# Four transformer layers on one core: MLP pieces, rotary products and normalizations put in other places of the order

### What does this kernel compute?

```python
h = layernorm(x) * (1 + scale1(c)) + shift1(c)
x = x + softmax(q(h) @ k(h).T * HD ** -0.5) @ v(h) @ Wo + bo        # 16 heads; rope on q and k in layer 1
h = layernorm(x) * (1 + scale2(c)) + shift2(c)
x = x + softmax(q(h) @ k(ctx).T * HD ** -0.5) @ v(ctx) @ Woc + boc
h = layernorm(x) * (1 + scale3(c)) + shift3(c)
x = x + gelu(h @ W1 + b1) @ W2 + b2                                 # layer 2: (a * gelu(gate)) @ W2
```

### Which lines change?

- An MLP whose slot and both neighbors are narrow (`among_narrow`) keeps its normalization slot, but its up-projection comes one slot later, and its up- and down-projection stand in the middle of the slot (ahead of the q and k projections of narrow heads) instead of at its end. Its GELU moves likewise on ScalarE.
- In slots that are not wide, the products with the cosines (VectorE) and the rotary work of GpSimd come at the slot's end, behind residuals, statistics and normalizations. In narrow slots down-projections come ahead of output projections.
- A plain MLP in a wide slot gets an aligned pair of neighboring banks of the ring.
- At the end, item 45 is normalized in slot 126 instead of 129; half of its up-projection is in slot 128 and half in 130 (before: all in 131), its down-projection in 132 (133). Item 46's GELU is in slot 132 (133). The last item is normalized by VectorE.
- The transposes of narrow heads come earlier in slots from 128 on; ScalarE's share of the shift now hangs on where GELUs are; the last two wide slots turn their heads back early; eight idle matmuls at the start are now three.

```diff
+TAIL_NORM = {ITEMS - 3: SLOTS - 2, ITEMS - 2: SLOTS + 2, ITEMS - 1: SLOTS + 5}
+TAIL_UP = {ITEMS - 3: SLOTS, ITEMS - 2: SLOTS + 4, ITEMS - 1: SLOTS + 5}
+TAIL_GELU = {ITEMS - 3: SLOTS + 2, ITEMS - 2: SLOTS + 4, ITEMS - 1: SLOTS + 5}
+TAIL_DOWN = {ITEMS - 3: SLOTS + 4, ITEMS - 2: SLOTS + 6, ITEMS - 1: SLOTS + 6}
+SPLIT = ITEMS - 3
+def mlp_slot(i):
+    return attention_out_slot(i - PAIRS) + (3 if GLU[layer_of(i)] else 2)
+def among_narrow(i):
+    return is_mlp(i) and i not in TAIL_UP and {mlp_slot(i) - 1, mlp_slot(i) + 1} <= set(NARROW_NO)
 def up_slot(i):
-    return TAIL_UP.get(i, attention_out_slot(i - PAIRS) + (3 if GLU[layer_of(i)] else 2))
+    return TAIL_UP.get(i, mlp_slot(i) + among_narrow(i))
 def norm_slot(i):
-    return TAIL_NORM.get(i, up_slot(i)) if is_mlp(i) else FIRST[i] - lead(i) - 1
+    return TAIL_NORM.get(i, mlp_slot(i)) if is_mlp(i) else FIRST[i] - lead(i) - 1
 def shared(n):
-    return n in NARROW_NO and not ups_at(n - 1)
+    return n in NARROW_NO and not gelus_at(n - 1) and n - 2 not in WIDE_NO
 def back_early(n):
-    return n in PLAIN_NO and n + 2 in PLAIN_NO
+    return n in PLAIN_NO
+def results_at(n):
+    early = [i for i in downs_at(n) if among_narrow(i)]
+    late = [i for i in downs_at(n) if i not in early]
+    return early + (late + outs_at(n) if n in NARROW_NO else outs_at(n) + late)
...
+        if n in WIDE_NO and i not in GLU_MLP:
+            at = min((range(r, r + 2) for r in range(RING_AT, BANKS, 2)), key=lambda some: max(free[r] for r in some))
+            for u in range(2):
+                place(("up", i, u), among=(at[u],))
...
 # GpSimd
-                for m in wide_qk_at(n):
-                    if m in ROPE_NO:
-                        rotate(m)
+                if n in WIDE_NO:
+                    rotate_all(n)
...
+                if n not in WIDE_NO:
+                    rotate_all(n)
 # ScalarE
                 for m in wide_qk_at(n):
                     take_qk(m)
+                for i in gelus_at(n):
+                    if among_narrow(i):
+                        gelu(i)
                 for i in narrow_qk_at(n):
                     take_qk8(i)
...
 # VectorE
-                for m in wide_qk_at(n):
-                    if m in ROPE_NO:
-                        multiply_by_cos(m)
+                if n in WIDE_NO:
+                    multiply_all_by_cos(n)
...
+                        if i + PAIRS == ITEMS - 1:
+                            finish_normalize(ITEMS - 1)
...
+                if n not in WIDE_NO:
+                    multiply_all_by_cos(n)
 # TensorE
+                if n >= SLOTS and pair_end(n - 3):
+                    turn_heads8(n - 3)
                 for i in norms_at(n):
                     turn_norm(i)
...
                 for m in wide_qk_at(n):
                     project_qk(m)
+                for i in results_at(n):
+                    if among_narrow(i):
+                        mlp_down(i)
+                for i in ups_at(n):
+                    if among_narrow(i):
+                        mlp_up(i)
                 for i in narrow_qk_at(n):
                     project_qk8(i)
...
-                for i in outs_at(n):
-                    project_out(i)
-                for i in downs_at(n):
-                    mlp_down(i)
+                for i in results_at(n):
+                    if not is_mlp(i):
+                        project_out(i)
+                    elif not among_narrow(i):
+                        mlp_down(i)
+                if up_slot(SPLIT) + 2 == n:
+                    mlp_up(SPLIT, range(F // 2, F))
                 for i in ups_at(n):
-                    mlp_up(i)
+                    if not among_narrow(i):
+                        mlp_up(i, range(F // 2 if i == SPLIT else F))
```

More of the change, by code:

```diff
@@ L205 @@
 LAST, LAST_ITEM = max(QUAD), max(NARROW_ITEMS)
-OUT_ORDER = [i for n in range(START, END) for i in outs_at(n) + downs_at(n)]
+OUT_ORDER = [i for n in range(START, END) for i in results_at(n)]
 OUT_NO = numbered(OUT_ORDER)
 NORM_NO = numbered(list(range(PAIRS)) + [i + PAIRS for n in range(START, END) for i in late_stats_at(n) + [
-    j for j in outs_at(n) + downs_at(n) if stats_slot(j) == n] if i + PAIRS < ITEMS])
+    j for j in results_at(n) if stats_slot(j) == n] if i + PAIRS < ITEMS])
 NORMT_NO = numbered(i for n in range(START, END) for i in early_norms_at(n) + norms_at(n))
@@ L247, in ring_places, with place @@
     pe, act, dve, probs = 0.0, 0.0, 0.0, {}
-    def place(key, banks=1):
+    def place(key, banks=1, among=range(BANKS)):
         nonlocal pe, act, dve
-        at = min((range(r, r + banks) for r in range(BANKS + 1 - banks)), key=lambda some: max(free[r] for r in some))
+        at = min((range(r, r + banks) for r in among if r + banks <= BANKS), key=lambda some: max(free[r] for r in some))
         places[key] = (at, [there[r] for r in at])
@@ L260, in place, with place_up @@
             there[r], free[r] = key, done
+    def place_up(n, i):
+        nonlocal act
+        if n in QUAD:
+            act += TABLES
+        if n in WIDE_NO and i not in GLU_MLP:
+            at = min((range(r, r + 2) for r in range(RING_AT, BANKS, 2)), key=lambda some: max(free[r] for r in some))
+            for u in range(2):
+                place(("up", i, u), among=(at[u],))
+        else:
+            for u in range(F if i in GLU_MLP else 1 if i == SPLIT else 2):
+                place(("up", i, u))
+        if n in QUAD:
+            act += TABLES
     place(("mod", 0))
@@ L303, in ring_places @@
             place(("ctx_proj", CTX_PROJ_AT[n]))
+        if n >= SLOTS and pair_end(n - 3):
+            place(("o8", n - 3))
         for i in norms_at(n):
@@ L310, in ring_places @@
                 dve += 1.4
+        for i in results_at(n):
+            if among_narrow(i):
+                place(("out", i))
+        for i in ups_at(n):
+            if among_narrow(i):
+                place_up(n, i)
         for i in narrow_qk_at(n):
@@ L315, in ring_places @@
                 place(("back", n - 2, half))
-        if pair_end(n - 3):
+        if n < SLOTS and pair_end(n - 3):
             place(("o8", n - 3))
@@ L321, in ring_places @@
             place(("v8", i))
-        for i in outs_at(n) + downs_at(n):
-            place(("out", i))
-        for i in ups_at(n):
[L325 to L330, removed]
+        for i in results_at(n):
+            if not among_narrow(i):
+                place(("out", i))
+        if up_slot(SPLIT) + 2 == n:
+            place(("up", SPLIT, 1))
+        for i in ups_at(n):
+            if not among_narrow(i):
+                place_up(n, i)
     return places
@@ L651, in normalize @@
                 nc.gpsimd.tensor_tensor(rstd[p][:], var_eps[p][:], minus_half[:], ALU.pow).then_inc(rstd_ready, 1)
+                if i == ITEMS - 1:
+                    return
                 pool.wait_ge(rstd_ready, k + 1)
@@ L729, in rotate, with rotate_all @@
                     nc.gpsimd.tensor_tensor(qk[c][:, j, :], by_cos[u][:, j, :], qk[c][:, j, :], op).then_inc(rotated_ready, 1)
+            def rotate_all(n):
+                for m in wide_qk_at(n):
+                    if m in ROPE_NO:
+                        rotate(m)
             def mask_k(i):
@@ L767, in _ @@
                     normalize_ctx(CTX_SCALE_AT[n])
-                for i in late_stats_at(n) + outs_at(n) + downs_at(n):
+                for i in late_stats_at(n) + results_at(n):
                     if i + PAIRS < ITEMS and stats_slot(i) == n:
@@ L951, in _ @@
                 for i in gelus_at(n):
-                    gelu(i)
+                    if not among_narrow(i):
+                        gelu(i)
         @block.vector
@@ L968, in take_stats, with finish_normalize @@
                 last.then_inc(mean_ready, 1)
-            def normalize_first():
-                dve.wait_ge(rstd_ready, 1)
-                nc.vector.scalar_tensor_tensor(out=offset[0][:], in0=mean_var[0][:, :, 0], scalar=-1.0, in1=rstd[0][:],
+            def finish_normalize(i):
+                p, k = i % PAIRS, NORM_NO[i]
+                dve.wait_ge(rstd_ready, k + 1)
+                nc.vector.scalar_tensor_tensor(out=offset[p][:], in0=mean_var[p][:, :, 0], scalar=-1.0, in1=rstd[p][:],
                                                op0=ALU.mult, op1=ALU.mult).then_inc(offset_ready, 1)
-                dve.wait_ge(offset_ready, 1)
+                dve.wait_ge(offset_ready, k + 1)
+                if i >= PAIRS:
+                    dve.wait_ge(normT_ready, NORMT_NO[i - PAIRS] + 1)
                 for b in range(NB):
-                    last = nc.vector.tensor_scalar(normed[0][:, b, :], xs[0][:, b, :], rstd[0][:, b:b + 1],
-                                                   offset[0][:, b:b + 1], ALU.mult, ALU.add)
+                    last = nc.vector.tensor_scalar(normed[p][:, b, :], xs[p][:, b, :], rstd[p][:, b:b + 1],
+                                                   offset[p][:, b:b + 1], ALU.mult, ALU.add)
```

(19 more changed lines are left out.)

### What does the profiler show before the change?

The page is one execution under the profiler, slowest core; times in us unless marked ns, Lnnn a source line. Parts: engine busy times, 40 slices in busy tenths (PEclk is TensorE's granted clock), DMA queues, the critical chain, the costliest instruction groups (busy, mean ns, idle before and its releaser), DMA issues.

```text
span 749.4 us, 24360 instructions
## 1 busy us (share of the span) xinstructions
PE 705.2 (94%) x10134; PEld 582.7 (78%) x10134; DVE 508.0 (68%) x817; ACT 436.1 (58%) x942; POOL 374.1 (50%) x590
## 2 busy tenths in 40 slices
PE   8899989899999999999999999999999978999877
PEld 7777767688788788787888888887888866777666
DVE  4899967587887977777454546455545556889682
ACT  3767676656535535636547455546456456677754
POOL 5467548999999999798111301110111304343322
PEclk9999999999999999999999999999999999999999
DMA  8400300000000030000002000000000000000000
GB/s 316 188 3 3 115 2 1 2 2 2 2 2 2 2 115 2 2 2 2 2 14 102 2 2 2 2 2 2 2 2 2 3 1 2 3 2 3 2 9 22
DMA packets 5676, 17.73 MB, mean 24 GB/s; under 512 B 1473, under 2 KB 3777, under 8 KB 4801
## 3 DMA queue, kind: packets, MB, share of 16 engines
q1 hardware_dynamic: 5568, 16.18, 5.8%
HBM read 15.65 MB, written 0.52 MB: 22 GB/s over the span
## 4 chain that ended last, share of the span: by engine, by line
PE 78%; DVE 13%; POOL 4%; issue 3%; ACT 2%; DMA 0%; POOLq 0%; ACTq 0%; DVEq 0%
PE ps L1229 9%; PE ps L1415 9%; PE ps L1347 8%; PE ps L1348 7%; PE ps L1391 7%; PE ps L1258 7%; DVE top L1022 6%; PE ps L1214 5%; PE ps L1195 5%; PE ps L1204 4%; DVE shifted L1035 4%; PE ps L1281 4%; PE ps L1294 3%; PE ps L1244 3%; PE ps L1372 3%
## 5 line engine op out<-in xcount | busy, mean ns | idle before, releaser
L806 ACT ACTIVATE probsT<-ps 128x512 f32<-128x512 f32 x216 | 121.8, 597 | 238.9 <-PE ps L1258 235.3
L1022 DVE TENSOR_REDUCE top<-ps 128x8 f32<-128x1024 f32 x128 | 156.4, 1222 | 36.5 <-PE ps L1195 26.1
L648 POOL TENSOR_TENSOR var_eps<-mean_var,epsilon 128x2 f32<-128x2 f32 x47 | 9.6, 204 | 280.3 <-DVE mean_var L967 280.3
L1035 DVE TENSOR_TENSOR shifted<-ps,top 128x1024 f32<-128x1024 f32 (+1 forms) x128 | 141.0, 1101 | 4.4
L723 POOL TENSOR_TENSOR qk<-unrotated,small_sb 128x512 f32<-128x512 f32 x64 | 103.3, 1633 | 14.5 <-ACT unrotated L887 14.1
L1229 PEld LDWEIGHTS ps<-v,probsT 128*64 128x64 f32 x2048 | 65.2, 137 | 35.8 <-issue 19.1
L1258 PE MATMUL ps<-small_sb,shifted 64*128 64x64 f32 x2048 | 89.7, 227 | 2.5 <-DVE mod_sum L994 1.4
L1258 PEld LDWEIGHTS ps<-small_sb,shifted 64*128 64x128 f32 x2048 | 75.8, 139 | 14.6 <-issue 4.0
L1114 DVE TENSOR_TENSOR xs<-ps,xs 128x256 f32<-128x256 f32 x48 | 20.2, 421 | 93.3 <-PE ps L1415 67.7
L1347 PE MATMUL ps<-hT,wide_w 128*128 128x256 f32 x256 | 81.6, 400 | 0.2 <-ACT probsT L806 0.2
L729 POOL TENSOR_TENSOR qk<-by_cos,qk 128x512 f32<-128x512 f32 x64 | 81.7, 1297 | 0.0
(11 more groups left out here) (132 smaller groups left out, 1320.1 us busy)
## 6 DMA issues: line engine op xcount, KB each, us to landing
wide_w<-weights_dram SPq DMA_DIRECT2D x4, 2048.0 KB, 9.0
w_sb<-weights_dram SPq DMA_DIRECT2D x3, 512.0 KB, 13.0
wide_w<-mod_w_dram SPq DMA_DIRECT2D x1, 1408.0 KB, 10.0
small_sb<-small_dram SPq DMA_DIRECT2D x1, 1233.5 KB, 7.0
w_sb<-weights_dram SPq DMA_DIRECT2D x4, 256.0 KB, 11.7
w_sb<-weights_dram SPq DMA_DIRECT2D x1, 768.0 KB, 14.4
xs<-x_dram SPq DMA_DIRECT2D x4, 128.0 KB, 3.3
out_dram<-xs SPq DMA_DIRECT2D x4, 128.0 KB, 1.8
```

Source lines behind the costliest of these rows:

```text
L806: nc.scalar.activation(probsT[PROBS_AT[n]][:, :, HALF * half:HALF * half + HALF], ring(("turned", n, half)).rearrange("p (j n) -> p j n", ...
L1022: nc.vector.tensor_reduce(top[k % 2][:].rearrange("p (h b) -> p h b", h=banks), score_blocks(n), AX.X, ALU.max, negate=True).then_inc(top_ ...
L1035: nc.vector.tensor_tensor(shifted[k % 2][:, 0:some * each, :].rearrange("p (h b) m -> p h b m", b=each), score_blocks(n)[:, 0:some], top[k ...
```

### What were the times without the change?

| | |
|---|---|
| median of 3 runs | 751.44 us |
| profiled execution | 751.4 us, span 749.4 us |
| TensorE busy | 705.2 us (94%) |
| VectorE busy | 508.0 us (68%) |
| ScalarE busy | 436.1 us (58%) |
| GpSimd busy | 374.1 us (50%) |
| chain that ended last | PE 78%, DVE 13%, POOL 4%, issue 3%, ACT 2% |

### Faster or slower?

New time over old: 1.0057, so slower.

The changed kernel took 756.37 us (median of 20 runs, 754.42 to 758.41), the kernel before 751.34 us (20 runs): a ratio on record of 1.0057, with a 95% interval of 1.0043 to 1.007. It became slower by 0.6% (0.7% by the medians), where 739 us had been forecast.

What follows compares the result with a forecast made beforehand. It took the change to act where TensorE is not simply full but waits. Terms of 6, 5 and 2.5 us sum to 13.5 us, of which 12.5 us were taken off: 739.0 us, range 732.5 to 747.0.

Steps and rivals of the forecast that it cites:

- 6 us at the narrow MLPs: Slots 25, 29, 100 and 121: up- and down-projection a slot later and mid-slot save about 1.6 us per MLP.
- 5 us where narrow slots give way to rotary ones: Rotary products first in the chain, q and k not held behind a GELU: idle time and most slow clock go, about 5 us.
- 2.5 us at the end: After the last slots: item 45's down-projection leaves the chain and VectorE's last normalization is shorter, together 2.5 us.
- The down-projection that was to leave the chain: At the end: item 45's down-projection, 1.79 us, was to leave the chain ahead of the last up-projection.
- the last normalization on VectorE: At the end: VectorE's shorter normalization of the last item was to save somewhat less than 1 us.
- 5.6 us of excess per MLP: Narrow slots: two slots around an MLP took 5.93 and 5.80 us, 5.6 us over the pace of 3.07 us a slot.
- The slow clock of 0.71: Narrow-to-rotary stretch: TensorE lost 2 us, then ran at clock 0.71; most of it should go, within the 5 us term.
- the two steps that it was to come from: Narrow-to-rotary stretch: rotary products and normalizations first, and q and k no longer held up behind a GELU; about 5 us.
- counted as nothing: Neighboring banks, early back-turns and fewer idle matmuls were each given no gain in the sum.
- The forecast's strongest other side: GELUs with two table loads delay narrow q, k and following slots; rotary products late for wide slots: 755 us; slower-by-over-1% chance 0.05.

### Why was the prediction wrong?

The forecast was 739.0 us, from 6 us at the narrow MLPs, 5 us where narrow slots give way to rotary ones, and 2.5 us at the end. It missed in sign: 756.37 us against 751.34 us.

**The main cause of the slowdown is the end, and there the wait for a bank.** The step that failed took it that a piece of an up-projection in a gap of TensorE costs nothing and takes its down-projection off the chain. The change cuts item 45's up-projection in two; both halves were given the same PSUM bank, and the second waited for the first half's GELU, behind a table load: TensorE was without work for 3.14 us, and the last item's transposes, next in its program order, waited with it. Then the granted clock fell to 0.50, the level of 1.2 GHz, for a good 6 us. The stretch from the last row maximum to the end took 29.09 us in place of 24.08 us. With the two halves in banks that nobody needs, it took 24.67 us, and the kernel 751.5 us; with the end's slots put back, the kernel took 750.61 us, where the kernel before took 751.55 us beside both. With the wait left in and filled with matmuls on zeros, the end took 26.20 us at a full clock, and the kernel 752.57 us. So of the 5.0 us about 2.9 are the clock (29.09 less 26.20), 1.5 the wait (26.20 less 24.67) and 0.6 the rest of the new order (24.67 less 24.08). The page "TensorE: Matmul & The Clock Gate" of the Trainium skill says, in its section "HAM oscillation — how this bites in real kernels", that idle gaps of TensorE put its clock back to half rate, so that one pays for a wait again when it is over; the trace agrees, with 3.14 us idle and 0.50 behind them. Such a wait is not the only thing that goes before a slow clock here: with the end's slots put back, and no wait for a bank, one profiled execution showed 0.50 in two places of the end (25.92 us) and another, with the narrow MLPs put back besides, in none (22.98 us). The share of 2.9 us is what this one pair of executions shows.

The down-projection that was to leave the chain did not: it ran on it, at 2.96 us in place of 1.79 us, behind GELU. The one part of this term that held is the last normalization on VectorE: with item 45 and the narrow MLPs back in their old slots, and the clock full, the end took 22.98 us, 1.1 us less than before, together with the earlier transposes. The forecast had 2.5 us.

**The narrow MLPs gave nothing; the term was 6 us.** The forecast took 5.6 us of excess per MLP against 4 us of matmuls and called the difference a wait that the new place would remove. What failed is that it counted only the two slots around the MLP. Near slot 121 the two slots of 5.86 and 5.80 us became 3.06 and 4.59, but the third went from 3.79 to 7.17: 0.6 us saved in all. Near slot 25 the result comes a slot later, and TensorE waited 2.26 us for the next item's normalization. Two runs that differ in this placement alone show it whole: it costs 1.6 us in slots 25 to 38 and gains 1.0 us in slots 98 to 104 and 0.6 us in 121 to 124, which is zero. Their medians say that it is no gain either: 750.61 us with the placement and 748.34 us without it, with more slow clock in the slower one; whether the placement brings that with it stays open.

GELU's two table loads stay on ScalarE wherever it is put, 1.28 us each. Near slot 121 they now lie on the chain, which did not run through them before: the down-projection waits there for a PSUM bank that ScalarE reads only behind the second load (the load starts at 708.62 us, the down-projection at 710.56 us). The page "ScalarE: Activation LUTs" of the Trainium skill gives, under "What ACT_TABLE_LOAD costs", 1283 ns for the load and 1380 ns more for a drain; here the load agrees, but it started 0.02 us behind the activation before it (731.32 to 731.34 us) and the next one 0.01 us behind its end (732.62 to 732.63 us), so by this trace a change of tables costs 1.3 us.

**Where narrow slots give way to rotary ones, 5 us of gain were forecast and 2.7 us lost.** The slow clock of 0.71 in the stretch of 140 to 145 us did go. But the two steps that it was to come from failed. Rotary products behind normalizations gave GpSimd nothing less to do: it sat idle for 3.5 us, waiting for the MLP's result, with a rotary product queued behind. And q and k were still held up behind a GELU: the chain runs through its two table loads (at 122.22 and 125.10 us) as it did before (at 115.07 and 117.95 us), then through the down-projection and the normalizations to the rotary products. With the rotary products put first again the kernel took 756.9 us, no better, and slots 25 to 38 took 94.5 us. Of the 2.7 us, 1.6 are the MLP placement (above); how the rest divides between the order and the clock's ups and downs is not settled.

**Two gains had been counted as nothing.** With neighboring banks for plain MLPs in wide slots, a wait of 1.14 us behind an up-projection is gone in two slots, 2.0 us in all. Slots 96 to 98, where down-projections now come ahead of the output projection, heads are turned back early and the shift is shared out otherwise, took 1.9 us less; which of these edits did it, no run shows. These, with the narrow gains, are why the profiled kernel was 1.9 us ahead at the last slot.

**The rest is most likely the clock.** The profiled execution is slower by 3.0 us, the medians differ by 5.0 us. The mean granted clock of the changed kernel's 20 runs is 0.984 to 0.991; of the 46 runs of the kernel before that stand beside the experiments it is 0.989 to 1.0. A mean of 0.986 over 755 us is some 21 us at 0.50 (0.014 times 755, doubled); the 0.998 of the profiled kernel before is 3 us by the same reckoning. Part of the 21 us is the end (7 us in the profile) and part the start (7 us); in five of seven further traces, each of the changed kernel with one or two things altered, there is a further slow stretch between slots 28 and 38, which the profiled execution of the changed kernel lacks, and there slots 25 to 38 took 94.5 to 96.5 us in place of 92.9 us.

The forecast's strongest other side, 755 us, had nearly the right number, in the main for the wrong place. It put the harm of GELU's table loads into the narrow slots and that of the late rotary products into the first wide ones; 2.7 us were indeed lost between slots 25 and 38, but the narrow slots from 98 on gained 1.9 us, and the main harm was done behind the last row maximum.

### What carries over to other kernels?

Before a piece of work is moved into a gap of an engine that works in order, look up what it waits for there, the buffer it writes to included, and what stands behind it in the program: a piece off the chain that waits puts everything behind it on hold. Two halves of one result need two banks if the first is to be read while the second is written, and whatever comes next needs one that is free as well: with another bank for the second half alone, the wait went on to the next transposes, at 2.19 us. Judge a move by the sum over the slots around it; and count a wait of TensorE twice, once for itself and once for the slower clock that may follow.

### What was not expected of the hardware?

Fourteen idle calls (28 matmuls on zeros in the trace, 3.29 us) in a wait went with an end that was 2.9 us shorter, though they compute nothing that is used; what differs is the clock, 1.00 in place of 0.50. And the same program can show a slow clock in one execution and not in another: with the end and the narrow MLPs put back, ten runs reached from 746.33 us (mean clock 1.0) to 753.22 us (0.986), a spread larger than anything that the change moved.
